# DLRM tower: TensorE's order of work, VectorE's late products in twos, and the first tile's gather ids by their own transfer

**Profiler page.** The page is one execution under the profiler, slowest core; times in us unless marked ns, Lnnn a source line. Parts: engine busy times, 40 slices in busy tenths (PEclk is TensorE's granted clock), DMA queues, the critical chain, the costliest instruction groups (busy, mean ns, idle before and its releaser), DMA issues.

```text
span 146.3 us, 4929 instructions
## 1 busy us (share of the span) xinstructions
PE 108.2 (74%) x2190; PEld 102.2 (70%) x2190; DVE 100.1 (68%) x194; ACT 39.2 (27%) x93; POOL 95.6 (65%) x103
## 2 busy tenths in 40 slices
PE   0000596577968984696999099999999879999982
PEld 0000595576857973696898099999889669999971
DVE  6399979999999989958637132070433499999510
ACT  0897000000093900000531303340741024103221
POOL 2777777778777877777777777777777778600000
PEclk9999999855797589559999857999999955999999
DMA  4959999910000045000002621014003301300000
GB/s 98 354 193 339 372 430 333 364 18 11 7 11 11 11 102 101 10 11 7 11 11 57 119 45 11 6 24 103 13 11 65 68 13 31 62 2 0 4 0 1
DMA packets 8577, 12.59 MB, mean 86 GB/s; under 512 B 2576, under 2 KB 6498, under 8 KB 8428
## 3 DMA queue, kind: packets, MB, share of 16 engines
q1 hardware_dynamic: 3943, 8.81, 18.2%
q10 hardware_dynamic: 1540, 2.67, 6.5%
q0 software_dynamic: 3072, 0.79, 4.9%
HBM read 9.73 MB, written 0.03 MB: 67 GB/s over the span
## 4 chain that ended last, share of the span: by engine, by line
PE 34%; POOL 23%; DVE 21%; issue 11%; ACT 6%; ACTq 2%; DMA 2%; DVEq 0%
POOL emb_b L288 23%; PE ps_look L676 8%; PE ps_look L621 7%; DVE onehot L462 6%; DVE pairs L473 6%; PE ps_h L621 4%; PE ps_h L676 4%; PE ps_gram L656 3%; DVE tbl L445 3%; PE ps_gram L645 3%; ACT gram L339 3%; PE ps_h L713 3%; DVE tbl L450 2%; ACTq L319 2%; PE ps_gram L621 2%
## 5 line engine op out<-in xcount | busy, mean ns | idle before, releaser
L288 POOL DMA_INDIRECT emb_b<-in_tbl,ids x96 | 95.0, 990 | 31.1 <-issue 28.6
L621 PE MATMUL ps_look<-tbl,onehot 128*128 128x96 bf16 x236 | 19.0, 248 | 22.0 <-DVE onehot L462 21.3
L339 ACT ACTIVATE gram<-ps_gram 50x400 f32<-50x400 f32 (+1 forms) x40 | 18.7, 467 | 55.3 <-PE ps_gram L645 54.5
L676 PE MATMUL ps_h<-z,w 126*128 126x128 f32 (+2 forms) x264 | 32.3, 282 | 0.0
L621 PEld LDWEIGHTS ps_look<-tbl,onehot 128*128 128x128 bf16 x236 | 16.0, 123 | 23.0 <-DVE tbl L450 16.3
L676 PEld LDWEIGHTS ps_h<-z,w 126*128 126x128 f32 (+2 forms) x264 | 31.3, 198 | 0.2
L526 DVE COPY gram<-ps_gram 38x304 f32<-38x304 f32 (+1 forms) x24 | 12.1, 504 | 21.2 <-PE ps_gram L645 20.6
L462 DVE TENSOR_SCALAR onehot<-id_all,iota_f 128x1280 bf16<-128x1280 f16 (+2 forms) x56 | 24.9, 504 | 0.6 <-PE ps_look L621 0.4
L645 PE MATMUL ps_gram<-emb_t 16*50 16x50 f32 (+1 forms) x1024 | 15.6, 227 | 7.4 <-issue 5.3
L645 PEld LDWEIGHTS ps_gram<-emb_t 16*50 16x50 f32 (+1 forms) x1024 | 13.3, 125 | 9.8 <-issue 6.3
L621 PE MATMUL ps_h<-tbl,onehot 128*128 128x96 bf16 x154 | 13.3, 259 | 3.1 <-DVE pairs L473 2.6
(11 more groups left out here) (43 smaller groups left out, 78.5 us busy)
## 6 DMA issues: line engine op xcount, KB each, us to landing
id_all<-id_scratch SPq DMA_DIRECT2D x4, 832.0 KB, 11.8
w<-in_w_slots SPq DMA_DIRECT2D x1, 2816.0 KB
emb_b<-in_tbl,ids POOLq DMA_INDIRECT x96, 2.5
tbl<-in_small_tbl ACTq DMA_DIRECT2D x2, 400.0 KB, 4.0
tbl<-in_small_tbl ACTq DMA_DIRECT2D x3, 256.0 KB, 5.2
z<-gram SPq DMA_DIRECT2D x8, 80.0 KB
w<-in_W_top SPq DMA_DIRECT2D x1, 512.0 KB, 14.2
z<-gram SPq DMA_DIRECT2D x3, 144.0 KB
```

The source lines that it names most:

```text
L288: pool.indirect_dma_start(out=emb_b[:, t % 2, k, 0:DIM], out_offset=None, in_=a[f"tbl_{BIG[k]}"], in_offset=bass.IndirectOffsetOnAxis(ap=i ...
L339: act.activation(samples(t, r, q, half), filled(t, q, half), ACT.Copy).then_inc(gram_out_act, 1)
L621: last = pe.matmul(look_bank(t, b)[:, 2 * PARTS * k:2 * PARTS * (k + 1)], lhsT=onehot[:, c % OH_RING, s - GROUPS[g][0], :], rhs=tbl3[:, at ...
L676: return pe.matmul(h1_at(t, c), lhsT=w1[0:r, s, c * P:(c + 1) * P], rhs=z[0:r, t % 2, s, :], start=start, stop=stop)
```

**Old kernel.**

| | before |
|---|---|
| median of 3 runs | 149.53 us (149.51 to 151.32) |
| the profiled execution's own time | 148.16 us |
| its span | 146.3 us |
| granted TensorE clock, mean | 0.872 |
| TensorE busy | 108.2 us (74%) |
| VectorE busy | 100.1 us (68%) |
| GpSimd busy | 95.6 us (65%) |
| ScalarE busy | 39.2 us (27%) |

**Computes.**

```python
# ids (512, 50), tbl_f (1000 .. 125000, 16), dense_ctx (512, 16), all f32 but the ids
e = jnp.stack([tbl_f[ids[:, f]] for f in range(50)], axis=1)   # (512, 50, 16)
gram = jnp.einsum('bid,bjd->bij', e, e)
z = gram[:, I, J]                                              # the 1225 pairs i < j
h = jnp.concatenate([z, dense_ctx], axis=1)                    # (512, 1241)
h = jnp.maximum(h @ W_top1 + b_top1, 0.0)                      # 512 wide
h = jnp.maximum(h @ W_top2 + b_top2, 0.0)                      # 256 wide
y = h @ W_top3                                                 # (512, 1)
```

**Modification.** TensorE's calls are reordered, and layer 2 of a tile can be split into its halves. `emb_s` and `emb_b` become one tensor, in which the small fields of tiles 2 and 3 lie just ahead of their big ones, so that one VectorE product covers all fields. The first two late fields of the last tile are still made one at a time, the other ten in five pairs. The late slots have 49 rows for either field of a pair instead of 48 and 49. The ids of tile 0's big fields come in a transfer of their own, issued first, and GpSimd waits for this one before tile 0 and for the whole one before tile 1. The third layer of tile 2 is written to a bank of `ps_gram`.

```diff
-LATE_AT = FIELDS - 2
-LATE_ROWS = LATE_AT + FIELDS - 1
+LATE_AT = FIELDS - 1
+LATE_ROWS = 2 * LATE_AT
...
-SLOT_ROWS = [127] * 4 + [123] + [126] * 6
+SLOT_ROWS = [127] * 4 + [123] + [127] * 6
...
+SMALL_AT = [0, NS, 2 * NS, 2 * NS + FIELDS]
+BIG_AT = [SMALL_AT[2 + t % 2] + NS for t in range(TILES)]
+LAST_AT = SMALL_AT[TILES - 1]
...
+SINGLE = 2
...
-        emb_s = sb("emb_s", [P, TILES, NS, PAD], f32)
-        emb_b = sb("emb_b", [P, 2, NB, PAD], f32)
+        emb = sb("emb", [P, 2 * NS + 2 * FIELDS, PAD], f32)
...
+        def y_at(t):
+            return ps_gram[QUADS - 1][:, 0:1] if t == LAST - 1 else ps_h2[:, 2 * P:2 * P + 1]
...
         def _(sp):
+            sp.dma_start(ids_first[:, :], a["ids"].rearrange("(p t) f -> p t f", t=TILES)[:, 0, NS:FIELDS]
+                         ).then_inc(ids_first_in, 16)
             sp.dma_start(ids[:, :, :], a["ids"].rearrange("(p t) f -> p t f", t=TILES)).then_inc(ids_in, 16)
...
-            pool.wait_ge(ids_in, 16)
...
             def gather(t, k, done):
+                at = ids[:, t, NS + k:NS + k + 1] if t else ids_first[:, k:k + 1]
...
+            pool.wait_ge(ids_first_in, 16)
             early(0)
             late(0)
+            pool.wait_ge(ids_in, 16)
             early(1)
...
@@ scalar
             late_move(2)
-            last_to_z(0)
-            last_to_z(1)
-            last_to_z(2)
+            for s in range(5):
+                last_to_z(s)
             relu1(2)
-            last_to_z(3)
+            last_to_z(5)
             relu2(2)
-            last_to_z(4)
+            relu1(LAST)
             copy_y(2)
-            last_to_z(5)
-            relu1(LAST)
             relu2(LAST)
             copy_y(LAST)
...
@@ vector
             def last_dots(k):
...
-                dve.tensor_tensor(prod[:, k % 2, 0:NS, :], emb_s[:, LAST, :, 0:DIM],
-                                  emb_b[:, b, big:big + 1, 0:DIM].broadcast_to((P, NS, DIM)), ALU.mult
+                dve.tensor_tensor(prod[:, k // 2 % 2, k % 2, 0:f, :], emb[:, LAST_AT:LAST_AT + f, 0:DIM],
+                                  emb[:, LAST_AT + f:LAST_AT + f + 1, 0:DIM].broadcast_to((P, f, DIM)), ALU.mult
                                   ).then_inc(prod_ok, 1)
-                dve.tensor_tensor(prod[:, k % 2, NS:NS + big, :], emb_b[:, b, 0:big, 0:DIM],
-                                  emb_b[:, b, big:big + 1, 0:DIM].broadcast_to((P, big, DIM)), ALU.mult
-                                  ).then_inc(prod_ok, 1)
...
+            def last_dots_pair(k):
+                f = EARLY + k + 1
+                dve.wait_ge(last_in[k], 16)
+                dve.wait_ge(last_in[k + 1], 16)
+                dve.tensor_tensor(prod[:, k // 2 % 2, :, 0:f, :],
+                                  emb[:, LAST_AT:LAST_AT + f, 0:DIM].rearrange("p (o f) d -> p o f d", o=1
+                                                                               ).broadcast_to((P, 2, f, DIM)),
+                                  emb[:, LAST_AT + f - 1:LAST_AT + f + 1, 0:DIM].rearrange("p (k o) d -> p k o d", o=1
+                                                                                           ).broadcast_to((P, 2, f, DIM)),
+                                  ALU.mult).then_inc(prod_ok, 1)
+                dve.wait_ge(prod_ok, SINGLE + (k - SINGLE) // 2 + 1)
+                dve.tensor_reduce(dots[:, k // 2, :].rearrange("p (k f) -> p k f", k=2)[:, :, 0:f],
+                                  prod[:, k // 2 % 2, :, 0:f, :], axis=AX.X, op=ALU.add).then_inc(dots_ok, 2)
...
-            for k in range(LATE):
+            for k in range(SINGLE):
                 last_dots(k)
+            for k in range(SINGLE, LATE, 2):
+                last_dots_pair(k)
...
@@ tensor
+            second(0)
             gram_round(2, 0)
-            second(0)
+            third(0)
             first(1, 0)
-            third(0)
             gram_round(2, 1)
             first(1, 1)
             first(1, 2)
             first(1, 3)
             gram_round(LAST, 0)
             second(1)
+            early_slots(2, 0)
             gram_round(LAST, 1)
             third(1)
-            for c in range(HIDDEN1 // P):
-                early_slots(2, c)
-
-            gram_late()
+            early_slots(2, 1)
+            early_slots(2, 2)
+            early_slots(2, 3)
             early_slots(LAST, 0)
             early_slots(LAST, 1)
+
+            gram_late()
             early_slots(LAST, 2)
+            early_slots(LAST, 3)
             flip(0)
-            early_slots(LAST, 3)
             flip(1)
-            late_slots(LAST, LATE_SLOT, LATE_SLOT + 1)
+            late_slots(LAST, LATE_SLOT, LATE_SLOT + 2)
             pe.wait_ge(late_z_in[2], 32)
-            late_slots(2, LATE_SLOT, LATE_SLOT + 3)
+            late_slots(2, LATE_SLOT, LATE_SLOT + 2)
             flip(2)
-            late_slots(2, LATE_SLOT + 3, SLOTS)
-            late_slots(LAST, LATE_SLOT + 1, LATE_SLOT + 3)
+            late_slots(2, LATE_SLOT + 2, LATE_SLOT + 4)
             flip(3)
-            second(2)
-            late_slots(LAST, LATE_SLOT + 3, LATE_SLOT + 4)
+            late_slots(LAST, LATE_SLOT + 2, LATE_SLOT + 3)
+            late_slots(2, LATE_SLOT + 4, SLOTS - 1)
             flip(4)
+            late_slots(2, SLOTS - 1, SLOTS)
+            late_slots(LAST, LATE_SLOT + 3, LATE_SLOT + 5)
+            second_half(2, 0)
+            flip(5)
+            second_half(2, 1)
+            late_slots(LAST, LATE_SLOT + 5, SLOTS)
             third(2)
-            late_slots(LAST, LATE_SLOT + 4, LATE_SLOT + 5)
-            flip(5)
-            late_slots(LAST, LATE_SLOT + 5, SLOTS)
-            second(LAST)
+            last_second()
             third(LAST)
```

More of the change, by code:

```diff
@@ L64 @@
 LATE_SLOT = 5
-LATE_AT = FIELDS - 2
-LATE_ROWS = LATE_AT + FIELDS - 1
-MOVES = [(97, 18, 5, 6, 0, 12), (0, 32, 0, 5, 0, 33), (37, 32, 0, 5, 0, 28), (69, 27, 0, 5, 0, 23),
-         (96, 22, 0, 5, 0, 18), (115, 11, 5, 6, 0, 6), (32, 5, 0, 5, 32, 33), (118, 5, 0, 5, 0, 1)]
+LATE_AT = FIELDS - 1
+LATE_ROWS = 2 * LATE_AT
+MOVES = [(98, 18, 5, 6, 0, 12), (0, 32, 0, 5, 0, 33), (37, 32, 0, 5, 0, 28), (69, 27, 0, 5, 0, 23),
+         (96, 22, 0, 5, 0, 18), (116, 11, 5, 6, 0, 6), (32, 5, 0, 5, 32, 33), (118, 5, 0, 5, 0, 1)]
 DENSE_AT, DENSE_ROWS, DENSE_SLOTS = 123, 4, 4
-SLOT_ROWS = [127] * 4 + [123] + [126] * 6
+SLOT_ROWS = [127] * 4 + [123] + [127] * 6
 SP_MOVES = [3, 4, 4, 4]
+SMALL_AT = [0, NS, 2 * NS, 2 * NS + FIELDS]
+BIG_AT = [SMALL_AT[2 + t % 2] + NS for t in range(TILES)]
+LAST_AT = SMALL_AT[TILES - 1]
 OH_RING = 6
+SINGLE = 2
 def dlrm_tower(nc, a, out):
@@ L96, in dlrm_tower @@
         ids = sb("ids", [P, TILES, FIELDS], i32)
+        ids_first = sb("ids_first", [P, NB], i32)
         ids_t = sb("ids_t", [NS, TILES, P], i32)
@@ L109, in dlrm_tower @@
         pairs = sb("pairs", [P, NS, 2, DIM], f32)
-        emb_s = sb("emb_s", [P, TILES, NS, PAD], f32)
-        emb_b = sb("emb_b", [P, 2, NB, PAD], f32)
+        emb = sb("emb", [P, 2 * NS + 2 * FIELDS, PAD], f32)
         emb_t = sb("emb_t", [P, 2, QUAD, FIELDS], f32)
-        prod = sb("prod", [P, 2, FIELDS - 1, DIM], f32)
+        prod = sb("prod", [P, 2, 2, FIELDS - 1, DIM], f32)
         dots = sb("dots", [P, LATE // 2, LATE_ROWS], f32)
@@ L128, in dlrm_tower @@
         ps_h2 = pb("ps_h2", [P, 512], f32)
-        ids_in, ids_t_in = sem("ids_in"), sem("ids_t_in")
+        ids_in, ids_first_in, ids_t_in = sem("ids_in"), sem("ids_first_in"), sem("ids_t_in")
         tbl_in = [sem(f"tbl_in{g}") for g in range(len(BANKS))]
@@ L257, in late_move @@
             def late_move(t, k):
-                rows = LATE_AT + k
-                sp.dma_start(z[LATE_AT * k:LATE_AT * k + rows, t % 2, LATE_SLOT:SLOTS, :],
-                             gram[0:rows, EARLY + k:FIELDS:2, :]).then_inc(late_z_in[t], 16)
+                sp.dma_start(z[LATE_AT * k:LATE_AT * (k + 1), t % 2, LATE_SLOT:SLOTS, :],
+                             gram[0:LATE_AT, EARLY + k:FIELDS:2, :]).then_inc(late_z_in[t], 16)
             for t in range(2):
@@ L284, in _ @@
             pool.iota(diag_i[:, :], pattern=[[1, P]], base=0, channel_multiplier=-1).then_inc(diag_ok, 1)
-            pool.wait_ge(ids_in, 16)
             def gather(t, k, done):
+                at = ids[:, t, NS + k:NS + k + 1] if t else ids_first[:, k:k + 1]
                 pool.indirect_dma_start(
-                    out=emb_b[:, t % 2, k, 0:DIM], out_offset=None, in_=a[f"tbl_{BIG[k]}"],
-                    in_offset=bass.IndirectOffsetOnAxis(ap=ids[:, t, NS + k:NS + k + 1], axis=0),
+                    out=emb[:, BIG_AT[t] + k, 0:DIM], out_offset=None, in_=a[f"tbl_{BIG[k]}"],
+                    in_offset=bass.IndirectOffsetOnAxis(ap=at, axis=0),
                 ).then_inc(done, 16)
@@ L361, in late_move @@
                 act.dma_start(z[LATE_AT:LATE_ROWS, t % 2, LATE_SLOT:SLOTS, :],
-                              gram[0:FIELDS - 1, EARLY + 1:FIELDS:2, :]).then_inc(late_z_in[t], 16)
```

(60 more changed lines are left out.)

**Predicted.** GpSimd's gathers and a nearly full TensorE were taken to set the second half; little of the order's 3.0 us would reach the end, leaving about 1.9 us won inside the tail: 147.6 us, range 145.4 to 149.8.

**Effect.** Slower: a run takes 2.9% more time than it did.

The changed kernel took 153.63 us (median of 4 executions, 152.59 to 154.72) against 149.52 us: a ratio of 1.0288, interval 1.0236 to 1.034. It is slower, by some 4 us. The span of the profiled execution is 151.8 us.

What follows compares the result with a forecast made beforehand.

Steps and rivals of the forecast that it cites:

- The failing step: TensorE, after tile 2 at about 110.3 us: waits some 3.7 us for the last tile's moves, starts its tail near 114 us.
- the part of tile 2 put ahead of the last Gram round: TensorE before the last Gram round: one early part of tile 2, 1.2 us, leaves the last tile's moves about 1.8 us earlier.
- The step from issue to landing: Last tile's moves: land at about 114 us, an estimated 2.3 us after their 2.98 us of issue.
- The hoisted layer: TensorE before tile 2's Gram round: layer 2 of tile 0 fills a 4.11 us hole; what follows moves up 3.0 us.
- an idle time of 0.52 us: TensorE's wait for the last turned rows: only 0.52 us, so an earlier first gather matters little.
- The rival: Hole at 110 us lasts longer, last tile's early parts at half clock: late Gram 2 to 3 us later, 150.0 us; no separate chance.
- The ids' own transfer: Kernel's start: the smaller ids load moves the first gather by about 0.3 us, most of the wait being latency; matters little.
- VectorE's pairs: VectorE's products in twos: save about 0.2 to 0.45 us a pair, end near 135.3 us instead of 137.31 us, not the bound.
- The gain in the tail: TensorE's tail: about 1.9 us from late Gram's gap, last flip's wait, slot order and tile 2's layers under ScalarE waits.

**Why the prediction was wrong.**

**The outcome and its cause.** Forecast were 147.6 us (145.4 to 149.8); measured were 153.63 us against 149.52 us, a ratio of 1.0288. The cause is where one call stands: two parts of layer 1 of the last tile were put ahead of the late Gram of tile 2, and they need rows that transfers bring only at 118.14 us. TensorE takes its calls in order, so it stood 4.03 us, then ran the two parts mostly at half clock, 4.01 us, and began the late Gram 8.25 us later than before (122.12 us against 113.87 us); 2.8 us of that came back, most of it since the two parts moved ahead were no longer to be done behind it, and the last product of the kernel started 5.42 us later (148.94 against 143.52 us). With the late Gram alone put back ahead of the two parts, the changed kernel took 148.73 us (0.9929 of before). With that call alone moved behind them in the kernel before, it took 154.21 us (1.0359). With the order kept and the wait taken away (the two parts read rows that had landed long ago), it took 148.52 us (0.9898).

**The failing step: the wait was seen, its price was not.** The prediction said that TensorE would wait some 3.7 us for the moves of the last tile; it waited 4.03 us. But it set the start of the work behind the wait (near 114 us) equal to that of before (113.87 us), and so counted the wait as free. That held only if TensorE got there 3 us early and the moves landed at 114 us. It came at 114.15 us, 0.8 us later than before, and the moves were issued from 112.81 us on, not 1.8 us earlier than 110.63 us but 2.2 us later: 1.2 us for the part of tile 2 put ahead of the last Gram round, which the prediction had counted, and the rest since TensorE was late already where it should have been 3 us early. The two delays go together, since one stream of TensorE's work leads to the moves and to the wait for them: the wait was 4.03 us here and 4.02 us in the changed kernel without the ids' own transfer, where TensorE came 0.5 us later still. The step from issue to landing was sized well: 5.3 us by estimate, 5.33 us measured (112.81 to 118.14 us; the last issue starts at 115.31 us, 2.83 us ahead of the landing). The Trainium skill's page "DMA: Bandwidth & Descriptors", in "Anatomy of one DMA — SWDGE (gpsimd) path", puts the fixed part of a GpSimd transfer at about 2.0 us. GpSimd's gathers landed a median of 2.4 us after their issue here, somewhat more; the moves go out on other queues, and these 2.83 us are what counts for them.

**The hoisted layer was sized at 3.0 us and is worth 1 us or nothing.** Layer 2 of tile 0 was said to fill a hole of 4.11 us ahead of a Gram round. But its input is ready only when about half of the hole has passed. That stood in the trace of before: the hole ran from 80.21 to 84.32 us, and ScalarE wrote the input until 82.23 us. In the changed kernel the layer started at 83.10 us, after 1.94 us of idle time, ran 3.09 us and pushed the round from 84.32 to 86.12 us. The first product of the next tile came 1.35 us earlier (88.50 against 89.85 us). Then a 1.36 us gap inside a Gram round and a stretch at a lower clock took it back; the row of that stretch has a granted clock of 0.57:

```profile
94.23:98.00 3.77, 3.77 (x24) 3.77 (x21) 2.87 (x7) 1.68 (x4) 2.86 (x4) 0.57 0.09 12
```

The 66 records from 94.23 us on took 9.17 us, where the same 66 took 7.63 us in an execution of the kernel with the late Gram put back. In the five profiled executions with this layer hoisted, TensorE was done with tile 2's early parts between 112.2 and 114.6 us; in the three without it, between 113.3 and 113.8 us. The one that came at 112.2 us had the late Gram next and waited 2.48 us for the last gathered rows of tile 2, which were turned by 114.64 us. That is a floor which the prediction read too lightly, from an idle time of 0.52 us: it meant that TensorE was 0.52 us ahead of GpSimd's rows, so that a late Gram which comes next starts no earlier for TensorE being 3 us ahead. With this order but the late Gram first the ratio was 0.9929, with TensorE's and ScalarE's orders of before 0.9936: the order as a whole brings nothing that shows. The hoist alone was not run.

**The rival was named and was too small.** The prediction's way to no gain was a longer hole with the early parts at half clock, priced at 2 to 3 us on the late Gram and 150.0 us. That is what happened, but with 8.25 us on the late Gram: 4.3 us because the hole ended at 118.18 us and not near 113.87 us, and 4.0 us for the two parts, which now stood ahead of it. The half clock's share is 1.6 us (4.01 against 2.40 us for the same 20 records). The granted clock was 0.97 in the hole, 0.60 behind it, and 1.00 for the same work without a hole. The Trainium skill's page "TensorE: Matmul & The Clock Gate", Part 1, says that the throttled clock is the default, that activity releases it and that idleness brings it back. The trace agrees in that the lower level stands behind the hole (0.50 from 118 to 120 us); in the hole itself 0.97 was granted.

**What was right.** The ids' own transfer was said to bring 0.3 us at the first gather and little beyond; it brought 0.40 us there and nothing at the second gather (4.98 against 4.99 us), and the change without it took 153.88 us against 153.63 us. VectorE's pairs were said to save 0.2 to 0.45 us each and to end near 135.3 us without being the bound: they ended at 135.11 us in the changed kernel, and the last pair took 3.67 us where the two fields took 3.96 us before. With the orders of before, what is left of the change gave 0.9936, interval 0.9891 to 0.9982.

**What stays open.** The gain in the tail, said to be 1.9 us, is not shown. Without the wait the whole change gave 0.9898 (interval 0.9825 to 0.9971), 1.5 us at the middle, and two early parts there were worked out from other rows of `z`. This interval overlaps that of the kernel with the orders of before, so no gain can be put down to the order of the tail, and how it divides among pairs, rows and order was not tried.

**What to carry to other kernels.**

Before a call is moved ahead on an engine that works in order, write down when each thing that it waits for lands, from issue to landing, and compare it with the moment at which the engine arrives: if it lands later, the call holds back everything behind it, and the wait is charged in full, here with a stretch at the lower clock after it. If the call waits for something that the same engine's earlier work sets off, a faster run up to it moves both ends of the wait, and the wait stays. Idle time ahead of a wait that ends in another engine's work is the engine's lead, not time to be won; filling holes further up only makes that lead longer. Before work is moved into a hole, find the moment at which its own input is ready: only the rest of the hole can be filled. A move of one call is quick to judge by its mirror: undo it alone in the new kernel and do it alone in the old one.

**What the runs showed of the hardware.**

The late Gram shows a gap of about 0.9 to 1.7 us that no semaphore ends ("issue") in all eight profiles, and it sits at a fixed place in TensorE's program, not in time. In the kernel before it came 8 records ahead of the late Gram's end (0.86 us); with two early parts, 20 records, moved ahead of it, it came 29 records (1.40 us; 1.30 us in the kernel before with that move; 28 records and 1.70 us without the wait) ahead of the end, that is, 20 or 21 records earlier in the Gram. Another stood 7 records ahead of the end of an earlier round, 1.36 us in the changed kernel. In the execution of 148.40 us with the late Gram put back, whose program is the same up to there, it was absent; there the 22 records just ahead of that round had taken 5.04 us instead of 2.70 us, at the lower clock. With TensorE's order of before none of the three profiles has it. What makes these gaps was not tried.

A gather that GpSimd issues under a product of VectorE is held up. In the changed kernel (VectorE's product, then the gather):

```profile
124.66 1.65 DVE L558 TENSOR_TENSOR prod<-emb 128x1440 f32<-128x1440 f32 x1
...
125.42 1.71 POOL L302 DMA_INDIRECT emb<-in_tbl,ids  x1 [0.30 <-issue]
```

An issue takes 0.94 us as a rule. This one began inside a product that ended at 126.31 us, and it ended at 127.13 us, 0.82 us after it. From 112 us on this holds in all eight profiles: every issue that took over 0.97 us had begun during such a product and ended 0.81 to 0.83 us after the product did, and none was stretched by a sum (`TENSOR_REDUCE`). An issue that began within 0.03 us of a product's start was not stretched. Longer products hold it up for longer: the five stretched issues of the changed kernel lost 2.4 us together, and its last gather began at 127.43 us instead of 126.29 us. That did not set the time here, as the kernels with these pairs but another order of TensorE show (0.9936 and 0.9929).

The product and the sum of the last pair of fields took VectorE 3.67 us in the changed kernel; the four products and two sums of the same two fields took 3.96 us before. A sum over 784 elements took 0.97 us and one over 1568 took 1.79 us, so most of an operation's time here is its elements, and the gain from joining is about 0.14 us a field.
